# The reciprocal root of the token norm moved from GpSimd to a Newton chain on VectorE

## The edit

The pow and its place in GpSimd's list go. VectorE computes the same reciprocal root at step 6 with 14 dependent instructions on 128x4 elements: a shift and a subtraction on the bits for a first guess, and four Newton steps of three instructions. Each waits on a semaphore for the one before. `NORM` no longer waits for another engine. The pow of the first stage (`block_root`) stays on GpSimd.

```diff
-X_LOAD, SUM0, SUM1, POW, NORM, TURN, LOGIT, TOP = -9, -3, 4, 9, 8, 9, 13, 14
+X_LOAD, SUM0, SUM1, ROOT, NORM, TURN, LOGIT, TOP = -9, -3, 4, 6, 8, 9, 13, 14
+NEWTON = 4
+ROOT_OPS = 2 + 3 * NEWTON
...
-        std = sb("std", [P, BT])
+        std, slope, half_bits = sb("std", [P, BT]), sb("slope", [P, BT]), sb("half_bits", [P, BT], i32)
...
-                if (s := super_at(slot, POW)) is not None:
-                    pool.wait_ge(eps_done, s + 1)
-                    pool.tensor_tensor(out=rstd[:], in0=veps[:], in1=mhalf[:], op=ALU.pow).then_inc(rstd_done, 1)
...
+            def root(s):
+
+                k = [ROOT_OPS * s]
+
+                def link(ins):
+                    k[0] += 1
+                    ins.then_inc(rstd_done, 1)
+                    dve.wait_ge(rstd_done, k[0])
+
+                dve.wait_ge(eps_done, s + 1)
+                link(dve.tensor_scalar(half_bits[:], veps[:].bitcast(i32), 1, None, ALU.logical_shift_right))
+                link(dve.tensor_scalar(rstd[:].bitcast(i32), half_bits[:], -1.0, float(0x5f3759df), ALU.mult, ALU.add))
+                for _ in range(NEWTON):
+                    link(dve.tensor_tensor(slope[:], rstd[:], rstd[:], ALU.mult))
+                    link(dve.scalar_tensor_tensor(out=slope[:], in0=slope[:], scalar=-0.5, in1=veps[:], op0=ALU.mult, op1=ALU.mult))
+                    link(dve.scalar_tensor_tensor(out=rstd[:], in0=slope[:], scalar=1.5, in1=rstd[:], op0=ALU.add, op1=ALU.mult))
...
+                if (s := super_at(slot, ROOT)) is not None:
+                    root(s)
                 if (s := super_at(slot, NORM)) is not None:
-                    dve.wait_ge(rstd_done, s + 1)
```

More of the change, by code:

```diff
@@ L704, in add_residual @@
                     dve.tensor_scalar(veps[:], mv[:, :, 1], 1e-5, None, ALU.add).then_inc(eps_done, 1)
+            def root(s):
[11 more added lines that the diff above has]
+                    link(dve.scalar_tensor_tensor(out=rstd[:], in0=slope[:], scalar=1.5, in1=rstd[:], op0=ALU.add, op1=ALU.mult))
+                assert k[0] == ROOT_OPS * (s + 1)
             def top_two(s):
```

## The program it belongs to

```python
x = x + dcnv2(ln_c(x), kernel, bias, offset_kernel, offset_bias)   # 9 taps, 4 bilinear corners each, sigmoid mask
t = to_tokens(x)                                                   # 16384 tokens of 256
n = ln_t(t)                       # (t - mean) / sqrt(var + 1e-5), the norm of this change
rw, re = top_k(softmax(n @ router_w.T), 2); rw = rw / rw.sum(-1)
t = t + n + sum over the 2 experts of rw * (gelu(n @ w1[e] + b1[e]) @ w2[e] + b2[e])
```

## The kernel as it stood

| what | value |
|---|---|
| median of 3 runs | 2689.9 us (2680.3 to 2690.55) |
| the profiled execution's own time | 2674.32 us |
| its span | 2672.5 us |
| busy TensorE matmul / VectorE / ScalarE / GpSimd | 89% / 71% / 59% / 69% |
| mean share of the DMA engines, 900 to 2450 us | 0.92 to 0.97 |
| GpSimd's convolution gathers, L435 | 1152 instructions, 1241.0 us, 1077 ns each |
| GpSimd's scatters L452 and gathers of the experts' rows L466 | 512 instructions, 536.7 us |
| GpSimd idle just before those three lines, ended by "issue" | 255.9 + 77.6 + 71.8 us |
| VectorE's corner sums, L822 | 3456 instructions, 1413.3 us, 478 ns each |

### Its profile

One profiled execution on the slowest core, in us unless ns is written; L12 is line 12 of the kernel. 1 busy time (PEld: TensorE's weight loads), 2 busy tenths in 40 slices (PEclk: granted clock), 3 DMA queues, 4 the chain that ended last, 5 costly groups with the idle time before them and its releaser, 6 DMA issues. The chain is left out here.

```text
span 2672.5 us, 48542 instructions
## 1 busy us (share of the span) xinstructions
PE 2366.2 (89%) x14600; PEld 2114.5 (79%) x14600; DVE 1898.9 (71%) x5467; ACT 1565.8 (59%) x3767; POOL 1850.9 (69%) x1735
## 2 busy tenths in 40 slices
PE   7899999968998998989998998899898987899592
PEld 7799898857987887878787887788787876798491
DVE  3689889767776778668876878677867786675012
ACT  3555555435655666567655665566665664677383
POOL 1555666877667777777777777777777777764534
PEclk9899999989999999999999999999999999999796
DMA  8999999989989999999999999999999998995464
GB/s 253 330 396 400 405 388 357 320 318 343 363 287 333 361 336 329 330 343 372 342 331 333 365 354 329 335 370 344 334 345 344 345 342 287 333 352 187 139 184 127
DMA packets 367759, 867.49 MB, mean 325 GB/s; under 512 B 49033, under 2 KB 177289, under 8 KB 367249
## 3 DMA queue, kind: packets, MB, share of 16 engines
q0 software_dynamic: 190464, 671.20, 69.0%
q1 hardware_dynamic: 175776, 191.60, 21.2%
q10 hardware_dynamic: 1264, 1.59, 0.2%
HBM read 723.38 MB, written 140.85 MB: 323 GB/s over the span
## 5 line engine op out<-in xcount | busy, mean ns | idle before, releaser
L822 DVE SCALAR_TENSOR_TENSOR arena<-arena,plan_st 128x256 f32<-128x256 f32 x3456 | 1413.3, 478 | 430.6 <-ACT arena L529 426.7
L435 POOL DMA_INDIRECT arena<-corner_table,plan_st x1152 | 1241.0, 1077 | 457.2 <-issue 255.9
L896 PE MATMUL psum<-wc_sb,bt 128*128 128x256 f32 x4608 | 1139.2, 391 | 159.0 <-ACT bt L534 158.2
L896 PEld LDWEIGHTS psum<-wc_sb,bt 128*128 128x128 f32 x4608 | 858.2, 194 | 291.8 <-ACT bt L534 189.2
L529 ACT ACTIVATE arena<-arena,plan_st 128x256 f32<-128x256 f32 x1152 | 562.1, 506 | 658.3 <-DMA arena<-corner_table,plan_st 649.3
L980 PE MATMUL psum<-ident,arena 128*128 128x128 f32 x2304 | 353.7, 277 | 20.7 <-DVE arena L822 20.6
L466 POOL DMA_INDIRECT yg<-ysort,pos x256 | 258.8, 1011 | 149.5 <-issue 71.8
L980 PEld LDWEIGHTS psum<-ident,arena 128*128 128x128 f32 x2304 | 293.3, 144 | 86.8 <-DVE arena L822 27.8
L452 POOL DMA_INDIRECT usort<-arena,pos x256 | 277.9, 1086 | 109.5 <-issue 77.6
L534 ACT ACTIVATE bt<-psum 128x512 f32<-128x512 f32 x576 | 334.5, 581 | 14.3 <-PE psum L980 13.3
L940 PE MATMUL psum<-experts,tile_buf 128*128 x1280 | 323.9, 380 | 0.0
(11 more groups left out here) (102 smaller groups left out, 1424.5 us busy)
## 6 DMA issues: line engine op xcount, KB each, us to landing
xin<-usort SPq DMA_DIRECT2D x160, 256.0 KB
ysort<-tile_buf SPq DMA_DIRECT2D x160, 256.0 KB
arena<-in_x SPq DMA_DIRECT2D x64, 512.0 KB, 10.9
corner_table<-arena SPq DMA_DIRECT2D x128, 256.0 KB, 7.6
arena<-corner_table,plan_st POOLq DMA_INDIRECT x1152, 6.9
out<-acc SPq DMA_DIRECT2D x128, 128.0 KB, 5.4
usort<-xin SPq DMA_DIRECT2D x40, 256.0 KB
experts<-in_wblk SPq DMA_DIRECT2D x1, 4108.0 KB, 16.5
```

What stands on the lines that cost most here:

```text
L435: pool.indirect_dma_start(ring[r], None, tables[s // BLOCKS], bass.IndirectOffsetOnAxis(ap=plan_st[:, v // HU, CORNERS, v % HU:v % HU + 1] ...
L822: dve.scalar_tensor_tensor(out=dst, in0=ring[(2 * slot + t) % RING][:, q * C:(q + 1) * C], scalar=plan_st[:, v // HU, q, v % HU:v % HU + 1 ...
L896: ins = pe.matmul(psum[:, h, t * C:(t + 1) * C], bt[:, q % 2, n:n + P], wc_sb[:, w:w + C], start=False, stop=k9 == TAPS - 1 and k == KC - ...
```

## Forecast, written ahead of the run

The prediction took the gathers, issued by a GpSimd with almost no slack, to bound the main loop. Of 64 us taken from GpSimd, 46 would be given back or lost, leaving 18 us net gain: 2672 us, range 2645 to 2708.

## On the chip

New time over old: 1.0117, so slower.

The changed kernel took 2720.58 us (2707.0 to 2727.58, 4 runs) against 2689.68 us, ratio 1.0117 with a 95% interval of 1.0081 to 1.0153: 31 us slower. The profiled executions, 2672.5 and 2725.3 us of span, stand a little further apart than the medians, since the one of before is among its fastest runs and the one of after among its slowest.

What follows compares the result with a forecast made beforehand.

Steps and rivals of the forecast that it cites:

- What sets the pace: Main loop: the gathers set the pace; GpSimd, issuing them, has almost no slack, 1664 issues at about 1.05 us plus gaps, 2183 us.
- What the pow cost GpSimd: GpSimd's list: removing 32 pows saves about 34 us of pow, 24.6 us of waiting and some 6 us of issue, together 64 us.
- net gain: Whole run: 18 us faster, the 64 us taken from GpSimd less 46 us given back or lost to other waits.
- The chain's length: VectorE: 14 added dependent instructions, gaps between links an estimated 0.2 us each, 2.8 us a block, 90 us in all.
- What the chain costs: VectorE hides it in long slots; in short ones GpSimd waits for the ring; about three quarters of 64 us lost.
- The way to the other side: Chain in the ring, gather and sum loop in most blocks: half its 90 us plus ring waits outweigh the gain, about 2715 us; slower 0.24.

## Looking back

### Why the prediction was wrong

The main cause of the measured +31 us: the chain makes VectorE 2.8 us late once in each of the 32 blocks, VectorE then catches up on its corner sums (six instructions a slot, each with two inputs from SBUF) in longer unbroken runs, and an indirect DMA that GpSimd begins to issue inside such a run can be held until about 0.8 us after the run's end. The 1664 issues of the main loop took 1842.1 us after and 1777.7 before. With a wait of VectorE for its own last sum at the head of each slot, which breaks the runs, the changed kernel took 2631.3 us and the kernel before 2636.4, where it took 2686.0 without: the slowdown is gone, and both are about 2% faster than the kernel before.

- **What sets the pace** (the gathers, and GpSimd that issues them, 2183 us of issues and the gaps between them): right. The sum is that of the rows, 1777.7 + 405.3 us; its "about 1.05 us" an issue is 1.07 by them. Cutting the issues by 126 us with the break cut the changed kernel's time by 89.
- **What the pow cost GpSimd** (64 us of pow, wait and issue): right in the main. Pow and wait took 60 us; the 6 us of issue did not show, since the idle time that ends by "issue" went from 405.3 to 415.9 us. With the pow gone and the chain cut to two instructions the kernel took 2662.1 us against 2686.0, 24 us faster. That this is near the 18 us that the prediction kept as its net gain confirms nothing: those were to be left with the whole chain.
- **The chain's length** (14 links of 0.2 us, 2.8 us a block, 90 us in all): right. The 32 chains took 2.78 us on the mean, 89 us in all.
- **What the chain costs** (hidden where slots are long; where they are short it delays the freeing of the ring of gathered rows, so that GpSimd waits; this and other waits give back 46 of the 64 us): this is the step that failed. Ring waits did come, 34 us more, within the 46 allowed. What the step left out is that an issue's duration depends on what VectorE is doing: the same 1664 issues took 64 us longer, a term that the prediction put at nothing. It took "about 1.05 us" as a constant of GpSimd, while the mean of the kernel before was itself a mixture of 1620 issues of 0.93 to 1.6 us and 44 of up to 6.4 us. The 60 us saved were spent by those 64, and the waits came on top. Without long runs the rest of the sum comes out near even, and not at a gain of 18 us: with the break in both kernels ring waits and issues together grew by 63 us in the profiled executions, for 59 of pow and wait, and the times differ by no more than the runs do.
- **The way to the other side** (about 2715 us, by the chain in the loop of ring, gather and sum): right in its time, 2715 against a measured 2720.6, but in part by luck. The chain is the cause, as it said: added alone, with the pow kept, it made 2715.5 us of 2686.0. But the loop as the prediction saw it, with ring waits for a price, comes out even once the runs are broken, and with the chain added alone the ring wait did not grow (180.4 against 182.4 us) while the issues took 35 us more.

How the changed kernel spends what it saves shows best step by step. Worked out from the starts of the gathers in the two traces: by how much the time from one slot's first gather to the next grew, summed over the blocks, at the steps where it moved most, for the change as it is and with the break in both kernels.

```
into step             9      10      11      12      13      14
the change, us      -45.5   +15.2   +27.4    +4.8   +21.7   +24.7
with breaks, us     -38.2   +15.2   +27.7    +2.1    +5.6    -1.1
```

The steps count slots from the end of a block's convolution; the pow stood at 9, the chain stands at 6, and GpSimd runs up to 5 slots ahead of VectorE. Into step 9 the pow is gone. At 10 and 11 GpSimd meets the ring that the chain has not freed: the saving is handed back, with or without breaks. At 13 and 14 VectorE is running without a break to catch up, and issues are held: those begun in these two stretches took 43.5 us longer with the change, 2.8 with breaks. Of the 46 us, 5 are left when the runs are broken.

The Trainium skill, in "SBUF — State Buffer", section "Who interferes with whom", says that a VectorE instruction with two SBUF inputs contends with a GpSimd instruction that reads SBUF, over a pair of ports that only one of them can hold at a time. The corner sum has two such inputs and the indirect issues take the numbers of their rows from SBUF tiles. The traces agree as to the two engines: in the changed kernel issues begun inside a run of sums take 1.23 us on the mean and others 0.97. But the wait is not always for one instruction: an issue of 8.02 us, begun 2.4 us into a run of 24 sums of 0.4 us each, was shut out by all that was left of the run. Which access of the issue is shut out no run here shows.

Left open: why far fewer issues are caught when the runs are broken (10 over 1.6 us in the changed kernel and 3 in the one before, in place of 67 and 44, where cutting each held issue at its slot's end would have left such issues of about 145 and 84 us in all), and how much of the chain's harm would come from any other 2.8 us on VectorE at that place. A plain delay of that length was not tried.

### What to carry to other kernels

Before moving work from an engine that issues indirect DMAs to one beside it, look at the spread of the issues' durations, not their mean: a tail of issues several times the usual length, each ending much the same time after a run of another engine's instructions, was here the sign that the second engine holds up the first. The price of the work added to that engine was then not its own time but the runs in which it caught up afterwards. A short wait that breaks those runs was worth more here (1.7 to 2.0%) than the work that was to be moved.

### What the runs showed of the hardware

- A GpSimd issue and a run of VectorE's two-input sums (0.40 us from one start to the next), in the changed kernel and the one before. Of the issues begun 75 to 375 ns after a sum's start, the medians in steps of 50 ns fall evenly from 1.21 to 0.97 us (0.96 before), so they end some 1.3 us after that sum's start wherever in it they began: they wait for that sum and then go. Most of the issues that are caught begin at a sum's very start: of those begun in its first 50 ns, 43 of 270 took over 1.6 us (34 of 289 before), of those begun later 24 of 614 (10 of 663). An issue that is not let in at the next boundary between two sums is mostly shut out to the end of the run. Why the first 50 ns matter no run shows.
- The break is small: where VectorE runs on from slot to slot, 12 sums take 5.02 us with it and 4.84 without, and 0.10 us lie between one slot's last sum and the next slot's first, where without the break the two overlap by 0.08. With these gaps no issue took over 2.47 us. Nor do the links of the chain, with 0.03 us between them, hold issues up: 63 issues begun within a chain of the changed kernel took 0.96 us on the mean and 1.04 at most.
